# Weighed values of attention turned by VectorE's 32x32 block transposes, and the order of work around the last weighing

## What was changed

The weighed values of a group are no longer copied out of PSUM, turned by TensorE and divided out of PSUM. VectorE turns each 32x32 block on its way out of PSUM (32 rows are one head's 16 values and 16 sums), divides in SBUF, and puts the quotients of two groups side by side; after each second group one more block transpose writes 128 rows of the turned heads. The rows of the projection's weights are permuted on the host to match. The two kinds of transpose on TensorE (`back` and `turn_heads`) are gone. ScalarE and VectorE split the turned heads into high and low parts from SBUF and no longer from PSUM. The first value projection of the next batch stands ahead of the last `weigh` of a batch, and `weigh` waits for the bank to be emptied instead of for the division.

```diff
+def projection_rows(H, D):
+    return np.arange(D).reshape(D // P, 2, 4, D // H).transpose(0, 2, 1, 3).reshape(D)
...
-        outT = sb("outT", [P, 2, S], F32)
+        blocks = sb("blocks", [P, 2, TB * G * 2 * HD], F32)
-        o_tok = sb("o_tok", [P, TB, D], F32)
-        oT_lo = sb("oT_lo", [P, TB, KC, P], F32R, o_at)
+        oT_raw = sb("oT_raw", [P, KC, S], F32)
+        oT_lo = sb("oT_lo", [P, KC, S], F32R, o_at)
...
             def turned_heads(b):
+                need(act, oT_raw_ok, b, KC)
+                need(act, y_ps, b - 1, TB)
                 for j in range(TB):
-                    bank = work[1 - j] if b < B - 1 else work[j]
-                    need(act, oT_ps, b, j + 1)
-                    nc.scalar.copy(oT_hi[:, j], bank.rearrange("p (c t) -> p c t", c=KC)).then_inc(oT_ok.sem, 1)
+                    at_j = slice(j * P, (j + 1) * P)
+                    nc.scalar.copy(oT_hi[:, :, at_j], oT_raw[:, :, at_j]).then_inc(oT_ok.sem, 1)
...
             def attend(b):
                 def normalise(g):
-                    need(dve, oTr_ps, b, g + 1)
-                    o = work[g % 2][:, S:2 * S].rearrange("p (j h e) -> p j h e", j=TB, h=G)
-                    nc.vector.reciprocal(rden[:, g % 2, :].rearrange("p (j h) -> p j h", j=TB),
-                                         o[:, :, :, HD]).then_inc(rden_ok.sem, 1)
+
+                    i = g % 2
+                    o = blocks[:, i, :].rearrange("p (n r) -> p n r", r=2 * HD)
+                    both = blocks[:, 0, :].rearrange("p (n r) -> p n r", r=2 * HD)
+                    need(dve, blocks_ok, b, g + 1)
+                    nc.vector.reciprocal(rden[:, i, :], o[:, :, HD]).then_inc(rden_ok.sem, 1)
                     need(dve, rden_ok, b, g + 1)
-                    scale = rden[:, g % 2, :].rearrange("p (j h) -> p j h", j=TB).unsqueeze(3)
-                    nc.vector.tensor_tensor(
-                        o_tok[:, :, g * G * HD:(g + 1) * G * HD].rearrange("p j (h d) -> p j h d", h=G),
-                        o[:, :, :, 0:HD], scale.broadcast_to([P, TB, G, HD]), ALU.mult).then_inc(norm_ok.sem, 1)
+                    nc.vector.tensor_tensor(both[:, :, i * HD:(i + 1) * HD], o[:, :, 0:HD],
+                                            rden[:, i, :].unsqueeze(2).broadcast_to([P, TB * G, HD]),
+                                            ALU.mult).then_inc(norm_ok.sem, 1)
+                    if i == 1:
+                        need(dve, norm_ok, b, g + 1)
+                        nc.vector.transpose(oT_raw[:, g // 2, :], blocks[:, 0, :]).then_inc(oT_raw_ok.sem, 1)
 
                 for g in range(NG):
                     need(dve, pv_ps, b, g + 1)
-                    nc.vector.tensor_copy(outT[:, g % 2, :], work[g % 2][:, 0:S]).then_inc(outT_ok.sem, 1)
-                    if g >= 1:
-                        normalise(g - 1)
+                    if g % 2 == 0:
+                        need(dve, oT_raw_ok, b, g // 2)
+                    nc.vector.transpose(blocks[:, g % 2, :], work[g % 2][:, 0:S]).then_inc(blocks_ok.sem, 1)
+                    normalise(g)
...
-                normalise(NG - 1)
...
             def turn_rows(b):
...
-                    if b >= 2 and j == 0:
-                        need(pe, oT_low, b - 2, TB)
...
             def value(b, j):
-                if b >= 1 and j == 0:
-                    need(pe, norm_ok, b - 1, NG - 1)
-                elif b >= 1:
-                    need(pe, oT_low, b - 1, 1)
+                if b >= 1:
+                    need(pe, blocks_ok, b - 1, NG - 1 + j)
...
-            def turn_heads(b, j, bank):
-                for c in range(KC):
-                    m = nc.tensor.transpose(bank[:, c * P:(c + 1) * P], o_tok[:, j, c * P:(c + 1) * P], ident[:, :])
-                m.then_inc(oT_ps.sem, 1)
...
-            def back(b, g):
-                need(pe, outT_ok, b, g + 1)
-                for j in range(TB):
-                    m = nc.tensor.transpose(work[g % 2][:, S + j * P:S + (j + 1) * P],
-                                            outT[:, g % 2, j * P:(j + 1) * P], ident[:, :])
-                m.then_inc(oTr_ps.sem, 1)
...
                 need(pe, v_out, b, TB)
-                for g in range(NG + 2):
+                for g in range(NG + 1):
                     if g < NG:
                         scores_t(b, g)
+                    elif b < B - 1:
+                        value(b + 1, 0)
                     if g == 0 and 1 <= b < B - 1:
                         project_heads(b - 1, 1)
-                    if 1 <= g <= NG:
+                    if g >= 1:
                         n = g - 1
                         if n >= 2:
-                            need(pe, norm_ok, b, n - 1)
+                            need(pe, blocks_ok, b, n - 1)
...
-                    if g == NG + 1 and b < B - 1:
-                        scores(b + 1, 0)
-                    if g >= 2:
-                        back(b, g - 2)
-                    if g == NG and b == B - 1:
-                        for n in range(2):
-                            ffn_turn(ffn1, n, FIRST_HT_BANKS[n])
+                if b < B - 1:
+                    scores(b + 1, 0)
+                else:
+                    for n in range(2):
+                        ffn_turn(ffn1, n, FIRST_HT_BANKS[n])
...
             for b in range(1, B - 1):
-                value(b, 0)
                 scores(b, 1)
-                pe.wait_ge(norm_ok.sem, norm_ok.count(b - 1, NG))
-                turn_heads(b - 1, 0, work[1])
                 scores(b, 2)
-                pe.wait_ge(v_out.sem, v_out.count(b, 1))
-                turn_heads(b - 1, 1, work[0])
                 value(b, 1)
...
             attend(B - 1)
-            need(pe, norm_ok, B - 1, NG)
-            for j in range(TB):
-                turn_heads(B - 1, j, work[j])
             ffn_front(ffn1, route1, w1_first, 0, 0, (0,))
```

More of the change, by code:

```diff
@@ L326, in build @@
         wqkv_hi = sb("wqkv_hi", [P, 3, KC, D], F32R, arena + H_AT)
-        oT_hi = sb("oT_hi", [P, TB, KC, P], F32R, arena + H_AT + W)
+        oT_hi = sb("oT_hi", [P, KC, S], F32R, arena + H_AT + W)
         bias_v = sb("bias_v", [P, D], F32, b2_at)
@@ L452, in build @@
         pv_ps = sig("pv_ps", NG)
-        outT_ok = sig("outT_ok", NG)
-        oTr_ps = sig("oTr_ps", NG)
+        blocks_ok = sig("blocks_ok", NG)
         rden_ok = sig("rden_ok", NG)
         norm_ok = sig("norm_ok", NG)
-        oT_ps = sig("oT_ps", TB)
+        oT_raw_ok = sig("oT_raw_ok", KC)
         oT_ok = sig("oT_ok", TB)
@@ L1084, in turned_heads_low @@
             def turned_heads_low(b, j):
-                bank = work[1 - j] if b < B - 1 else work[j]
+                at_j = slice(j * P, (j + 1) * P)
                 need(dve, oT_ok, b, j + 1)
-                nc.vector.tensor_tensor(oT_lo[:, j], bank.rearrange("p (c t) -> p c t", c=KC),
-                                        oT_hi[:, j].bitcast(F32), ALU.subtract).then_inc(oT_low.sem, 1)
+                nc.vector.tensor_tensor(oT_lo[:, :, at_j], oT_raw[:, :, at_j],
+                                        oT_hi[:, :, at_j].bitcast(F32), ALU.subtract).then_inc(oT_low.sem, 1)
             def attention_low(n):
@@ L1786, in project_heads @@
                     for c in range(KC):
-                        nc.tensor.matmul(work[j], heads[:, j, c, :], weight[:, c, :],
+                        nc.tensor.matmul(work[j], heads[:, c, j * P:(j + 1) * P], weight[:, c, :],
                                          start=(i == 0 and c == 0), stop=False)
@@ L2043, in _ @@
                 attend(b)
-            value(B - 1, 0)
             scores(B - 1, 1)
-            pe.wait_ge(norm_ok.sem, norm_ok.count(B - 2, NG))
-            turn_heads(B - 2, 0, work[1])
             scores(B - 1, 2)
-            pe.wait_ge(v_out.sem, v_out.count(B - 1, 1))
-            turn_heads(B - 2, 1, work[0])
             value(B - 1, 1)
@@ L2224 @@
         arrays["in_" + name] = np.ascontiguousarray(arrays["in_" + name][..., attention_columns(H, D)])
+    arrays["in_L0_attn_a_w_proj"] = np.ascontiguousarray(arrays["in_L0_attn_a_w_proj"][projection_rows(H, D)])
     bias = arrays["in_L0_attn_a_b_attn"]
```

## The program it belongs to

```python
# x: (4, 256, 512), 32 heads of 16
x = x + attention(layernorm(x))      # alibi bias, causal softmax, projection
x = x + ffn(layernorm(x))            # 3 experts, 2 chosen for each batch row
x = x + mlp(layernorm(x))            # gate, up, down, smaller half of the gate zeroed
x = x + ffn(layernorm(x))

def attention(h):
    q, k, v = split_heads(h @ w_attn + b_attn)
    scores = where(causal, q @ k.T * SCALE + alibi, -inf)
    out = softmax(scores) @ v                       # per head, 16 columns
    return merge_heads(out) @ w_proj + b_proj
```

## Baseline

| | |
|---|---|
| median of the timed runs | 670.3 us (lowest 668.91) |
| the profiled execution | 667.58 us, span 665.8 us |
| TensorE busy | 632.1 us (95%) |
| VectorE busy | 491.9 us (74%) |
| ScalarE busy | 343.7 us (52%) |
| the chain that ended last | TensorE 79%, VectorE 9%, ScalarE 4% of the span |
| granted TensorE clock, mean | 0.994 |
| attention, all four batches | about the first 240 us of the span |
| busy in 171 to 187 us (one `attend`) | TensorE 15.38, VectorE 13.08, ScalarE 11.46 of 16.00 us |
| busy in 187 to 224 us (maxima of the last batch, start of its `attend`) | TensorE 34.00, VectorE 33.89 of 37.00 us |

### Profiler output for the unedited kernel

One profiled execution on the slowest core, in us unless ns is written; L12 is line 12 of the kernel. 1 busy time (PEld: TensorE's weight loads), 2 busy tenths in 40 slices (PEclk: granted clock), 3 DMA queues, 4 the chain that ended last, 5 costly groups with the idle time before them and its releaser, 6 DMA issues.

```text
span 665.8 us, 10959 instructions
## 1 busy us (share of the span) xinstructions
PE 632.1 (95%) x4160; PEld 492.8 (74%) x4160; DVE 491.9 (74%) x947; ACT 343.7 (52%) x539; POOL 92.6 (14%) x185
## 2 busy tenths in 40 slices
PE   4987999999998899999999899999999999999997
PEld 4876679679776677887788676867867676788775
DVE  6756595787689989887699666385485898987656
ACT  4312735713624873522388997476493916344221
POOL 4411002202200121101142000100100230200000
PEclk9989999999999999999999999999999999999999
DMA  9395422331744431000062000000002205000000
GB/s 296 96 250 193 145 71 80 116 96 51 244 136 141 151 130 41 1 1 0 18 220 103 1 0 1 0 1 1 0 1 100 91 23 215 17 16 17 17 32 32
DMA packets 31934, 52.38 MB, mean 79 GB/s; under 512 B 3461, under 2 KB 17160, under 8 KB 30315
## 3 DMA queue, kind: packets, MB, share of 16 engines
q1 hardware_dynamic: 31306, 50.04, 23.5%
q10 hardware_dynamic: 576, 1.64, 1.1%
HBM read 43.07 MB, written 8.40 MB: 77 GB/s over the span
## 4 chain that ended last, share of the span: by engine, by line
PE 79%; DVE 9%; ACT 4%; SPq 2%; DMA 2%; ACTq 1%; issue 1%; POOL 1%; DVEq 0%
PE ps L2083 16%; PE ps L1948 14%; PE ps L1915 13%; PE ps L1771 5%; PE ps L2147 4%; PE ps L2167 4%; PE ps L1787 3%; PE ps L2156 3%; DVE nmax L1127 2%; SPq L532 2%; PE ps L1924 2%; PE ps L1751 2%; PE ps L1856 1%; PE ps L2139 1%; ACT sign_junk L1013 1%; DVE nmax L1124 1%
## 5 line engine op out<-in xcount | busy, mean ns | idle before, releaser
L842 ACT ACTIVATE probsT<-ps 128x1536 f32<-128x1536 f32 x32 | 46.2, 1451 | 22.6 <-PE ps L1846 22.5
L882 ACT ACTIVATE funs<-ps 128x512 f32<-128x512 f32 x16 | 9.5, 596 | 88.2 <-PE ps L1917 78.7
L708 POOL TENSOR_SCALAR ln_spread<-ln_moments 128x1 f32<-128x1 f32 x24 | 8.9, 372 | 266.4 <-DVE ln_moments L1199 266.2
L1205 DVE SCALAR_TENSOR_TENSOR junk<-x_sb,gate_row 128x512 f32<-128x512 f32 x48 | 41.5, 865 | 1.0
L1666 DVE COPY prodT<-ps 128x512 f32<-128x512 f32 (+2 forms) x24 | 10.4, 463 | 39.4 <-PE ps L2139 39.4
L1476 DVE SCALAR_TENSOR_TENSOR x_sb<-b_row,coef,x_sb 128x512 f32<-128x512 f32 x48 | 38.0, 792 | 1.8
L1127 DVE TENSOR_REDUCE nmax<-ps 128x4 f32<-128x1024 f32 x32 | 38.9, 1215 | 0.0
L1013 ACT ACTIVATE sign_junk<-mlp_size_next,minus_guess 128x1376 bf16<-128x1376 f32 x24 | 34.6, 1444 | 0.8
L1013 ACT ACTIVATE sign_junk<-mlp_size_main,minus_guess 128x1376 bf16<-128x1376 f32 x24 | 34.6, 1442 | 0.7
L943 ACT CAST aT_hi<-ps 128x512 fp32r<-128x512 f32 x32 | 17.2, 590 | 34.2 <-PE ps L1924 34.2
L701 POOL TENSOR_TENSOR parts<-resid,parts 128x512 bf16<-128x512 f32 x16 | 18.7, 1174 | 101.5 <-ACT parts L817 101.5
(11 more groups left out here) (312 smaller groups left out, 1785.2 us busy)
## 6 DMA issues: line engine op xcount, KB each, us to landing
cuts<-parts SPq DMA_DIRECT2D x16, 384.0 KB, 2.8
qst<-cuts SPq DMA_DIRECT2D x48, 128.0 KB, 2.8
w_first_raw<-in_L_ffn_w SPq DMA_DIRECT2D x6, 1024.0 KB, 7.6
w_second_raw<-in_L_ffn_w SPq DMA_DIRECT2D x6, 1024.0 KB, 9.3
kst<-cuts SPq DMA_DIRECT2D x36, 128.0 KB, 2.7
wqkv_raw<-in_L_attn_a_w_attn SPq DMA_DIRECT2D x3, 1024.0 KB, 8.1
wdT<-in_L_attn_b_w_down SPq DMA_DIRECT2D x1, 2560.0 KB, 10.0
wg_raw<-in_L_attn_b_w_gate SPq DMA_DIRECT2D x1, 2048.0 KB, 8.3
```

The source lines that it names most:

```text
L842: nc.scalar.activation(probsT[:, g % 2, :].rearrange("p (k n) -> p k n", k=3), slot[g % 2], ACT.Exp).then_inc(exp_ok.sem, 1)
L1205: nc.vector.scalar_tensor_tensor(out=junk[:, :], in0=x_sb[:, t, :], scalar=1.0, in1=gate_v[:, 0:D, e], op0=ALU.mult, op1=ALU.mult, accum_o ...
```

## Expected

TensorE was taken as the attention's busiest engine (15.38 of 16.00 us in one stretch). Savings of about 4, 4, 3.5 and 0 us by batch, less half a microsecond, made 11 us: 659 us, range 651 to 667.

## Measured

The kernel now needs 0.88% more time.

The changed kernel took 674.44 us (median of 10 runs, 671.94 to 678.86), the kernel before 668.01 us on the same chip. The ratio is 1.0088 with a 95% interval of [1.0052, 1.0125]: slower by a little under 1%. The profiled execution took 677.14 us, 2.7 us above the median of its kind, with a span of 675.4 us against 665.8 us. Its mean granted TensorE clock, 0.979, is also lower than in eight of the other nine runs (0.984 to 0.990), so the trace shows a little more of the loss by the clock than a typical run has.

The account below looks back on a forecast made before the run.

Parts of the forecast that it names:

- The sum: Whole kernel: about 4 us saved in each of the first two batches, 3.5 around the third, nothing in the fourth; 11 us.
- The next values ahead of the last weighing: First batch: the 2.79 us value projection fills time ahead of the next scores, which wait for keys until 81.76 us.
- VectorE's load: Head loops: block transpose replaces a copy at 0.42 us, every second step gets another; a router-product step costs 2.05 us.
- the way named for a slower result: Block transpose out of PSUM costs 0.84 us, every loop goes at VectorE's pace, 20 us eat the gain; about 679 us.
- the third batch's loop: Third batch's head loop: goes at VectorE's pace and saves nothing by itself; 3.5 us saved around it.
- The bound of 18.5 us of transposes: Attention, four batches: TensorE transposes taken out sum to 13.8 and 4.7 us, an upper bound of 4.6 us a batch.
- The last batch: Fourth batch's loop, full of router work: saves nothing, ends up to 1.7 us later; half a microsecond charged in the sum.

## Review

### Why the prediction was wrong

The prediction was 659 us with a range of 651 to 667; the kernel took 674.4 us, 6.4 us slower than before where 11 us of gain over the 670 us of the first runs were forecast. The main cause of the slowdown is the place of the next batch's first value projection, ahead of the last weighing, together with the work that VectorE got: with the projection put back behind the next scores and nothing else changed, the kernel took 665.8 us, and with 9.4 us of other work taken off VectorE and the projection left where it was, 663.8 us. Most of the loss lies in the seams, the stretches between the loops of two batches. The sum had about 4 us of gain for each of the first two batches and 3.5 around the third. Measured from first weighing to first weighing, the three took 1.3, 4.1 and 2.9 us longer.

- **The next values ahead of the last weighing, taken as a filler: the step that failed.** The prediction said that the projection of 2.79 us "now fills time" that TensorE would spend waiting for the keys. But it writes the bank of the group before, and VectorE has to empty that first; and it holds up the last weighing, on which VectorE waits. Measured: TensorE stood still 1.5, 2.6 and 1.8 us ahead of the projection in the three seams, VectorE up to 4.2 us behind it, then TensorE again, up to 3.6 us, for the maxima. In the first batch, the one that the prediction had in mind, the projection did run ahead of the scores, but then VectorE ended last: the chain of work that ended last runs through it from 82.51 to 93.82 us. Without the projection's new place the time fell by 8.6 us.
- **The clock, not in the sum at all.** Every duration in the prediction was one at the full clock. Behind gaps of 1.8 to 3.6 us the granted clock was 0.57 to 0.76, and projections of 2.8 us took 3.7 to 4.6 us. With useless matmuls added in the gaps and no wait removed the kernel took 670.9 us, 3.5 us less.
- **VectorE's load: the size right, the reach too small.** A block transpose out of PSUM was estimated at 0.42 us and took 0.44 us, so the way named for a slower result (double that price) was not what happened. That the third batch's loop would go at VectorE's pace was right (the chain that ended last goes through VectorE from 177.51 us to the end of that loop at 189.69), but this was charged to the loop alone. What is left over at the end of a loop is paid in the seam behind it. Fourteen router products cut from 512 to 32 columns, 9.4 us of VectorE's time, gave the changed kernel 10.6 us and the kernel before nothing that could be measured: slack of VectorE had turned into the critical path.
- **TensorE's removed work, taken as time.** The bound of 18.5 us of transposes was turned into a gain of 11 us. With the projection out of the way, the kernel is at 0.9979 of the kernel before, with an interval that holds 1: no gain could be measured. In that kernel the keys of the next batch land no earlier in the first two seams (the scores start at 81.37 us, before at 81.76, and at 134.32 us, before at 134.63), and in the third they are what the chain goes through (eleven issues by SyncE and a landing of 2.6 us, 175.10 to 185.48 us). Behind the keys of the second seam the chain is VectorE's. With VectorE lightened as well the kernel came to 663.0 us, 4.0 us below the kernel before on the same chip. So about 4 us of the 11 were reached, and only with less work on VectorE than this kernel has.
- **The last batch.** Up to 1.7 us of delay were forecast in the fourth loop. From its first weighing to its head projection it took 0.1 us longer. But that projection then ran at the half clock behind a wait of 2.5 us, 4.57 us instead of 2.75, which is nearly all of the 1.9 us that were lost from there on.

What stays open: the price of the second block transposes alone (7.1 us of VectorE's time) was not measured by itself; how the 8.6 us divide between waiting and clock was not either (that the half clock costs the changed kernel at least 3.5 us was); and no run made the keys land earlier, so that their part in the missing gain is read from the chain and not shown by a run.

### What to carry to other kernels

Work that is placed "into a gap" must need nothing that the gap's own cause holds back, and must not stand ahead of what the other engine waits for: read which engine frees its bank, and who waits behind it. Before work is moved from the busiest engine to the next, look at the seams and not only at the loop: what the receiving engine has left over at the end of the loop is paid there. And when waits of about 2 us appear on TensorE, count the slower matmuls that may follow them as well.

### What the runs showed of the hardware

Behind a gap of 1.79 us on TensorE, after a loop in which it was busy for 10.63 of 12.70 us, the granted clock fell: the 4.7 us that followed ran at 0.64. Eight matmuls of 512 columns ahead of the projection, whose products nobody read, brought it from 4.62 us to 3.00 us. The length of the gap alone does not decide it. With the projection put back, the clock was 0.52 in the 3 us around the end of a gap of 1.65 us (81 to 84 us) and stayed at 1.00 behind one of 1.75 us (139 to 147 us). What else decides it the runs do not show.

VectorE's 32x32 block transpose of 128x256 float32 took 442 ns from PSUM to SBUF and 446 ns within SBUF, where the plain copy of the same size out of PSUM took 421 ns. The page VectorE: DVE Perf Modes of the Trainium skill (section The three transpose paths) says that this transpose works within 32x32 blocks only and never makes one whole 128x128 transpose; the kernel's host-side permutation of the projection's rows is what such a layout asks for.
